# The state-space scan, its gate and its output projection as side items of the experts' loop

### What is the reference?

```python
# experts (dense: every expert sees every token)
w = normalised(max(softmax(x @ Wg + bg) - 0.125 * sigmoid(x @ Wt + bt), 0))
h = gelu(einsum('td,edf->etf', x, W1) + b1[:, None, :])      # 8 experts, 512 hidden
out = einsum('te,etd->td', w, einsum('etf,efd->etd', h, W2) + b2[:, None, :])

# state-space block
z, xBC, dt = split(u @ W_in.T)                 # 256, 512, 4 columns
xBC = silu(causal_depthwise_conv(xBC, conv_w, conv_b))       # 4 taps
x, B, C = split(xBC); dt = softplus(dt + dt_bias); A = -exp(A_log)
def step(h, inp):                              # over the tokens; 4 heads of 64, state 128
    dA_t, dtx_t, B_t, C_t = inp                # dA = exp(dt * A), dtx = dt * x
    h = h * dA_t[:, :, None, None] + dtx_t[..., None] * B_t[:, None, None, :]
    return h, einsum('bhpn,bn->bhp', h, C_t)
y = (scan(step) + D * x) * silu(z)
out = (y / sqrt(mean(y * y) + eps) * norm_w) @ W_out.T
```

### Which lines change?

Each engine walks one numbered list of slots: slots 0 to 127 are the pairs of the experts' loop, and the slots from 130 follow it. Tables give every slot its side items. Tiles 0 to 11 are scanned, gated and (tiles 0 to 7) projected out inside the loop; the last group's projection, tiles 12 to 15 and the outputs of tiles 8 to 15 follow. Both sequences' tiles now go one after another, not side by side. The side items share two PSUM banks inside the loop. The two later blocks are gone. The inverse roots of these norms are powers on GpSimd, not square roots on ScalarE; the products behind tanh are on VectorE, not GpSimd; for tiles 12 to 15 the skip term is a product on TensorE. The diff is cut to its core.

```diff
+    def fold_eps(self, dve):
+        dve.wait_ge(self.var_ready, 1)
+        dve.tensor_scalar(self.var[:], self.var[:], 1.0 / DIM, EPS, ALU.mult, ALU.add).then_inc(self.var_ready, 1)
+    def pool_power(self, pool, minus_half):
+        pool.wait_ge(self.var_ready, 2)
+        pool.tensor_tensor(self.rstd[:], self.var[:], minus_half[:, 0:self.tiles], ALU.pow).then_inc(self.rstd_ready, 1)
+    def vector_scale(self, dve, src, dst):
+        dve.wait_ge(self.rstd_ready, 1)
+        for t in range(self.tiles):
+            dve.tensor_scalar(dst[:, t, :], src[:, t, :], self.mean[:, t:t + 1], self.rstd[:, t:t + 1],
+                              ALU.subtract, ALU.mult).then_inc(self.applied, 1)
...
+        OUTS = ((0, 4), (4, 8), (8, 12), (12, 14), (14, 16))
+        SKIP_BY_PE = 12
...
+        def item(p, kind, n, part=0, wait=1):
+            while len(PE_AT.get(p, ())) == 2:
+                p += 1
+            put(PE_AT, p, kind, n, part)
+            if kind in ("w", "u", "conv", "z", "sums", "seg", "tok", "yT"):
+                put(ACT_AT, p + wait, "take", (kind, n, part))
+            else:
+                name = {"dt": "raw", "carry": "carried", "intra": "finish_y", "wo": "w_out", "out": "add_out"}[kind]
+                put(DVE_AT, p + wait, name, n)
+            return p
...
+        def prepare(j, p):
+            p = item(p, "seg", j)
+            if j in (*range(1, 11), 13, 14):
+                put(ACT_AT, p + 1, "triangles", j + 1)
+            p = item(p + 1, "tok", j)
+            put(DVE_AT, p + 2, "mixes", j)
+            put(POOL_AT, p + 2, "inputs", j)
+        def finish(j, p):
+            item(p, "carry", j)
+            p = item(p + 1, "intra", j)
+            put(POOL_AT, p + 2, "gates", j)
...
+        def output(q, p):
+            put(ACT_AT, p, "square", q)
+            item(p, "yT", q, 0)
+            item(p, "yT", q, 1)
+            put(DVE_AT, p + 1, "square_sums", q)
+            put(POOL_AT, p + 2, "power", q)
+            item(p + 2, "out", q)
+        prepare(0, 83)
+        prepare(1, 85)
+        for j in range(7):
+            finish(j, 87 + 4 * j)
+            prepare(j + 2, 89 + 4 * j)
+        finish(7, 115)
+        for j in (8, 9, 10):
+            prepare(j + 1, 117 + 4 * (j - 8))
+            finish(j, 119 + 4 * (j - 8))
+        item(96, "wo", 0)
+        put(DVE_AT, 96, "diagonals", 0)
+        project(2, 1, 97)
+        output(0, 106)
+        output(1, 121)
...
+        finish(11, 130)
+        item(133, "u", 3)
+        item(134, "dt", 2)
+        put(ACT_AT, 136, "step_exp", 2)
+        for c in range(C_CONV_CHUNKS):
+            item(135 + c, "conv", 3, c)
+            put(DVE_AT, 136 + c, "convolve", 12 + c)
+            if c:
+                put(DVE_AT, 136 + c, "silu", 10 + c)
+        put(DVE_AT, 136, "softplus", 2)
+        item(138, "z", 3, 0)
+        item(139, "z", 3, 1)
+        put(ACT_AT, 140, "last_hyper", 0)
+        item(139, "sums", 2)
+        item(140, "yT", 2, 0)
+        item(142, "yT", 2, 1)
+        put(DVE_AT, 140, "silu", 14)
+        for n, (name, arg) in enumerate((("hyper", 11), ("triangles", 12), ("hyper", 12), ("triangles", 13), ("hyper", 13),
+                                         ("hyper", 14))):
+            put(ACT_AT, 140 if n < 4 else 141, name, arg)
+        put(POOL_AT, 141, "last_silu", 0)
+        put(ACT_AT, 143, "square", 2)
+        prepare(12, 141)
+        prepare(13, 143)
+        put(DVE_AT, 144, "square_sums", 2)
+        put(POOL_AT, 145, "power", 2)
+        finish(12, 145)
+        item(147, "out", 2)
+        prepare(14, 147)
+        finish(13, 149)
+        prepare(15, 151)
+        finish(14, 153)
+        put(ACT_AT, 156, "square", 3)
+        put(DVE_AT, 157, "square_sums", 3)
+        put(POOL_AT, 158, "power", 3)
+        finish(15, 155)
+        item(157, "yT", 3)
+        item(159, "out", 3)
+        item(160, "yT", 4)
+        put(ACT_AT, 160, "square", 4)
+        put(DVE_AT, 161, "square_sums", 4)
+        put(POOL_AT, 162, "power", 4)
+        item(163, "out", 4)
...
+        def side_bank_of(i):
+            return 6 + i % 2 if i < IN_LOOP else BANKS_AFTER[(i - IN_LOOP) % 8]
...
+                def token_inputs(j):
+                    x = tok[j % 2][:, 0:C_INNER].rearrange("p (h e) -> p h e", h=C_HEADS)
+                    wide = [P, C_HEADS, C_HEAD]
+                    after(pool, "tok", j)
+                    if j >= 2:
+                        pool.wait_ge(side_ready, SIDE_AT["intra", j - 2, 0] + 1)
+                    pool.tensor_tensor(dtx[j % 2][:], x, t.dt[:, j, :].unsqueeze(2).broadcast_to(wide), ALU.mult).then_inc(dtx_ready, 1)
+                    pool.wait_ge(dtx_ready, 2 * j + 1)
+                    after(pool, "sums", DT_SET[j])
+                    pool.tensor_tensor(dtx_end[j % 2][:], dtx[j % 2][:], t.decay[:, 2, j, :].unsqueeze(2).broadcast_to(wide),
+                                       ALU.mult).then_inc(dtx_ready, 1)
+                    if j >= SKIP_BY_PE:
+                        return
+                    if j >= 2:
+                        pool.wait_ge(gated, j - 1)
+                    pool.tensor_tensor(skipped[j % 2][:], x, t.skip[:].unsqueeze(2).broadcast_to(wide), ALU.mult).then_inc(skip_ready, 1)
+                def gates(j):
+                    gate = t.gate[:, j, :]
+                    y = chunk_y[j % 2]
+                    pool.wait_ge(y_ready, j + 1)
+                    if j < SKIP_BY_PE:
+                        y = skipped[j % 2]
+                        pool.wait_ge(skip_ready, j + 1)
+                        pool.tensor_tensor(y[:], y[:], chunk_y[j % 2][:], ALU.add).then_inc(y_used, 1)
+                        pool.wait_ge(y_used, j + 1)
+                    if j < 12:
+                        pool.wait_ge(silu_done, GATE_SILU[j] + 1)
+                    else:
+                        pool.wait_ge(last_gate, 2)
+                    pool.tensor_tensor(gate, y[:].rearrange("p h e -> p (h e)"), gate, ALU.mult).then_inc(gated, 1)
...
+                def segment(j, part, bank):
+                    pe.wait_ge(strict_ready, C_HEADS * (j + 1))
+                    for h in range(C_HEADS):
+                        mm = pe.matmul(ps[:, bank, h * P:(h + 1) * P], strict[j % 2][:, h, :], t.tri_le[:], start=True, stop=True)
+                    return mm
+                def turn_tokens(j, part, bank):
+                    pe.wait_ge(silu_done, TOKEN_SILU[j] + 1)
+                    for k in range(3):
+                        pe.transpose(ps[:, bank, k * P:(k + 1) * P], t.conv[:, k, j * P:(j + 1) * P], g.ident[:])
+                    return pe.matmul(ps[:, bank, 3 * P:], t.conv[:, 2, j * P:(j + 1) * P], t.conv[:, 3, j * P:(j + 1) * P],
+                                     start=True, stop=True)
+                def carry(j, part, bank):
+                    pe.wait_ge(state_zero, BATCH)
+                    pe.wait_ge(state_ready, 2 * j)
+                    pe.wait_ge(dtx_ready, 2 * j + 2)
+                    pe.matmul(ps[:, bank, 0:C_INNER], t.conv[:, 3, j * P:(j + 1) * P],
+                              state[j // SEQ_TILES][:].rearrange("p h e -> p (h e)"), start=True, stop=True)
+                    return pe.matmul(ps[:, bank, C_INNER:], tok[j % 2][:, 2 * P:3 * P],
+                                     dtx_end[j % 2][:].rearrange("p h e -> p (h e)"), start=True, stop=True)
+                def intra(j, part, bank):
+                    pe.wait_ge(mix_ready, j + 1)
+                    for h in range(C_HEADS):
+                        mm = pe.matmul(ps[:, bank, h * C_HEAD:(h + 1) * C_HEAD], mix[j % 2][:, h, :], dtx[j % 2][:, h, :],
+                                       start=True, stop=j < SKIP_BY_PE)
+                        if j >= SKIP_BY_PE:
+                            if h == 0:
+                                pe.wait_ge(diag_ready, 2)
+                            half = slice(h % 2 * C_HEAD, (h % 2 + 1) * C_HEAD)
+                            mm = pe.matmul(ps[:, bank, h * C_HEAD:(h + 1) * C_HEAD], t.conv[:, h // 2, j * P:(j + 1) * P],
+                                           skip_diag[:, h // 2, half], start=False, stop=True)
+                    return mm
...
+                for p in range(LAST):
+                    if p < SLOTS:
+                        up(*divmod(p, PAIRS))
+                    if B_AHEAD <= p < SLOTS + B_AHEAD:
+                        down(*divmod(p - B_AHEAD, PAIRS))
+                    if p in beside:
+                        work, n = beside[p]
+                        work(n)
+                    for item in PE_AT.get(p, ()):
+                        side(item)
...
+                    elif kind == "seg":
+                        if n >= 2:
+                            act.wait_ge(side_ready, SIDE_AT["intra", n - 2, 0] + 1)
+                        act.activation(mix[n % 2][:].rearrange("p h k -> p (h k)"), src, ACT.Exp).then_inc(copied, 1)
+                    elif kind == "tok":
```

(143 more changed lines are left out.)

690 lines of the change are left out of this document (271 added, 419 removed).

### What did one profiled run look like?

One profiled execution on the slowest core, in us unless ns is written; L12 is line 12 of the kernel. 1 busy time (PEld: TensorE's weight loads), 2 busy tenths in 40 slices (PEclk: granted clock), 3 DMA queues, 4 the chain that ended last, 5 costly groups with the idle time before them and its releaser, 6 DMA issues. The chain is left out here.

```text
span 1184.1 us, 20991 instructions
## 1 busy us (share of the span) xinstructions
PE 971.3 (82%) x7890; PEld 627.8 (53%) x7890; DVE 748.3 (63%) x1305; ACT 628.3 (53%) x936; POOL 393.7 (33%) x429
## 2 busy tenths in 40 slices
PE   5547888888699999999845864789897987989887
PEld 4212333332277767777535764356676553666655
DVE  3868888873232212256565875689985657998753
ACT  2304766768554334656446723666564347756432
POOL 0011322332200000019242880375681135667402
PEclk8957999999889999999966987899999899999979
DMA  4331110002300000000000001111111100121101
GB/s 143 110 104 29 40 39 9 2 2 79 85 1 1 1 1 1 1 1 1 1 0 1 0 5 62 37 24 40 37 38 37 59 1 19 29 48 38 29 1 36
DMA packets 29009, 35.22 MB, mean 30 GB/s; under 512 B 9839, under 2 KB 19183, under 8 KB 28655
## 3 DMA queue, kind: packets, MB, share of 16 engines
q1 hardware_dynamic: 26836, 29.78, 9.3%
q10 hardware_dynamic: 2080, 4.19, 1.2%
HBM read 21.58 MB, written 4.19 MB: 22 GB/s over the span
## 5 line engine op out<-in xcount | busy, mean ns | idle before, releaser
L646 ACT ACTIVATE hd_probs<-hd_ring 128x1024 f32<-128x1024 f32 (+1 forms) x192 | 148.1, 814 | 86.4 <-PE hd_ring L579 84.3
L1004 PEld LDWEIGHTS moe_ps<-early_moe_w,moe_hidden 128*128 128x128 f32 x1024 | 133.1, 192 | 57.6 <-issue 55.9
L1154 ACT ACTIVATE moe_hidden<-moe_ps,moe_b 128x512 f32<-128x512 f32 x128 | 87.2, 686 | 119.7 <-PE moe_ps L993 119.5
L1242 DVE SCALAR_TENSOR_TENSOR all_x<-moe_ps,moe_weight,all_x 128x128 f32<-128x128 f32 x128 | 36.0, 344 | 160.5 <-PE moe_ps L1004 160.5
L1004 PE MATMUL moe_ps<-early_moe_w,moe_hidden 128*128 128x128 f32 x1024 | 133.8, 275 | 0.0
L993 PE MATMUL moe_ps<-moe_xT,early_moe_w 128*128 128x512 f32 x256 | 132.1, 602 | 0.0
L1915 POOL TENSOR_TENSOR la_turned<-la_qk,loc_turn 128x512 f32<-128x512 f32 x64 | 102.3, 1621 | 69.9 <-PE la_A L1989 64.5
L664 DVE TENSOR_REDUCE hd_block_max<-hd_ring 128x2 f32<-128x1024 f32 x96 | 115.8, 1218 | 15.1 <-PE hd_ring L558 8.1
L898 POOL TENSOR_SCALAR moe_th<-moe_th 128x1024 f32<-128x1024 f32 (+1 forms) x12 | 29.3, 2439 | 249.6 <-ACT moe_th L1127 249.6
L558 PE MATMUL hd_ring<-att_ka,att_qa 48*128 48x512 bf16 (+3 forms) x384 | 66.4, 360 | 35.5 <-PEq L57 19.4
L528 POOL TENSOR_SCALAR_AFFINE_SELECT hd_probs<-hd_probs 128x256 f32<-128x256 f32 x128 | 50.6, 405 | 134.4 <-ACT hd_probs L646 133.2
(11 more groups left out here) (335 smaller groups left out, 2115.8 us busy)
## 6 DMA issues: line engine op xcount, KB each, us to landing
la_v_before<-la_v SPq DMA_DIRECT2D x60, 130.0 KB, 2.3
att_parts<-prj_parts SPq DMA_DIRECT2D x24, 128.0 KB, 2.4
att_qa<-att_parts SPq DMA_DIRECT2D x96, 32.0 KB
early_moe_w<-L_ffn_W ACTq DMA_DIRECT2D x1, 2048.0 KB, 9.4
loc_turn<-c_local_turn SPq DMA_DIRECT2D x2, 1024.0 KB, 6.1
att_ka<-att_parts SPq DMA_DIRECT2D x16, 96.0 KB
loc_wqkv<-L_ffn_wqkv SPq DMA_DIRECT2D x6, 256.0 KB, 3.0
att_ka<-att_parts SPq DMA_DIRECT2D x16, 64.0 KB
```

The source lines that it names most:

```text
L646: act.activation(probs[:, n // 2 % A_PROBS, :, p, 0:w], ring[:, buf, :, 0:w], ACT.Exp).then_inc(free[buf], 1)
L1004: mm = pe.matmul(ps[:, EO + e % 2, tl * P:(tl + 1) * P], hidden[:, k % 4, tl * P:(tl + 1) * P], g.moe_w2[:, e, c, :], start=(c == 0 and tl ...
L1154: act.activation(hidden[:, k % 4, :], ps[:, k % 4, :], ACT.Gelu_apprx_tanh, bias=b1[:, e, c:c + 1]).then_inc(gelu_done[k % 4], 1)
```

### What were the times without the change?

| what | before |
|---|---|
| median of 3 runs | 1186.51 us (1185.11 to 1186.64) |
| profiled execution | 1185.85 us |
| its span | 1184.1 us |
| mean granted TensorE clock | 0.92 |
| TensorE busy | 971.3 us (82%) |
| VectorE busy | 748.3 us (63%) |
| ScalarE busy | 628.3 us (53%) |
| GpSimd busy | 393.7 us (33%) |

### What did the forecast say?

The prediction took TensorE to bound the experts' loop and chains of waits the stretch behind it. From 1186.5 us it took 75, added 46 of TensorE work and 9 of stalls: 1166.5 us, predicted as 1166, range 1147 to 1184.

### Did it help?

The kernel now needs 2.6% less time.

| | kernel before | changed kernel |
|---|---|---|
| median of 4 runs each | 1185.81 us (1184.79 to 1186.64) | 1154.67 us (1153.09 to 1155.89) |
| ratio, with 95% interval | 1 | 0.9737 (0.972 to 0.9754) |
| span of the profiled execution | 1184.1 us | 1152.9 us |
| mean granted clock | 0.92 | 0.935 |

The changed kernel is 31.1 us faster. The forecast was 1166 us, a gain of 20 us. Only the stretch from the first Gelu of the experts' loop to the last residual add of the output projection differs in kind. The local layers are the local attention and the MLP behind it, which the change leaves alone.

What follows compares the result with a forecast made beforehand.

Steps and rivals of the forecast that it cites:

- Anything given to TensorE in the loop lengthens it: In the experts' loop TensorE sets the pace, 0.86 ns a column; the added tiles, outputs and step sizes cost 46 us.
- 9 us of stalls: In the loop, allowed because a four-pair tile period holds 8.1 us of ScalarE in bursts longer than the two-pair lead.
- ScalarE is the tight spot: In the loop each tile adds 2.7 us of ScalarE work plus two table loads, 2.6 us, between Gelu and Exp.
- 71 us stay behind the loop: Tail for the last 512 tokens: about 37 us projection, convolution and softplus, four tiles at 6 us, 10 us last output.
- The first decay mask as the border of the projection: Behind the loop, projection, convolution and softplus were taken to run from 584 to the first decay mask at 628.4 us.
- the removed 146 us: Last Gelu at 583.8 to last output product at 729.8 us; only a 71 us tail stays, giving back 75 us.
- The slower outcome, 1203 us: Loads and waits stop TensorE about 3 us beyond the allowance, clock falls, tail stays near 85 us; slower had chance 0.10.

### Why was the prediction right in direction, near in size and wrong in its reason?

The main cause: the 31 us come from shorter work behind the loop, not from hiding the scan in the loop. With the same new code, but scan, gating and outputs of tiles 0 to 11 moved back behind the loop, the kernel took 1155.24 us, against 1154.67 us for the changed kernel and 1185.2 us for the one before. With all outputs last as well it took 1158.21 us. So some 27 of the 31 us remain when the last projection, the scan and the outputs all stand behind the loop. From the first Gelu of the loop to the last residual add the traces show 396.6 us before, 367.1 changed, 370.1 with the scan behind, and 373.2 with the outputs last too: 23 of the 29.5 us of this stretch are there without any overlap, and 4.6 us of that last kernel's 27 lie in the local layers, where nothing was edited.

- **"Anything given to TensorE in the loop lengthens it", at 0.86 ns a column, 46 us, plus 9 us of stalls.** The size was right: the loop grew by 54.8 us, 47.1 of TensorE's work and 7.7 of gaps. That the stalls came near 9 us was luck, as their reason was another (next point). The rule is at most two thirds right once the scan is in the loop: 10.5 us of repeated segment products there lengthened it by 6.8 us and the kernel by 4.3 us.
- **"ScalarE is the tight spot", for its table loads between Gelu and Exp.** The loads are there as forecast, 1.283 us each; the changed kernel has 19 ahead of Gelus where the kernel before has 5. This was wrong as the main reason of the stalls. With 22 loads, 28 us of ScalarE, taken out by tanh in place of Exp, the loop fell from 304.3 to 303.2 us, TensorE's gaps in it from 8.7 to 6.2 us, and the kernel by about 3 us. What makes the other 5 us of added gaps stays open. The Trainium skill, "ScalarE: Activation LUTs", section on what a table load costs, gives about 1283 ns for the load and a drain beside it; the trace agrees on the load, and no run here shows the drain as a cost of its own. The same page, "Table sets", has tanh in exp's set; the changed kernel agrees, with a tanh at 660.8 us and an exponential at 663.2 us without a load between.
- **"71 us stay behind the loop".** It was 62.8 us. Split at the last silu and the last gate product, the projection, convolution and silus took 35.6 us (forecast 37, set without a working under the 44 us of the kernel before), the four tiles 23.3 (forecast 24), and the last output 3.9 (forecast 10). The output is the term that was mis-sized: the last four tiles are projected out in two pairs, and only the second pair's work follows the last gate product. The tail gives 8.2 of the 11.8 us of the miss. The stretch taken away was 147.1 us to the last add, not 146 (1.1), the stalls were smaller (1.3), the start of the loop (0.5), the local layers (1.2) and the kernel before (0.7) came out shorter, and TensorE's added work was 1.1 us more than 46.
- **The first decay mask as the border of the projection.** This reading misled, though the number came out. In the changed kernel the first masks of the last tiles are ready at 665 us, and the first turn of tokens waits for the silus until 674.5 us. What sets the stretch is VectorE's chain: with two of three convolution taps left out there (6.2 us of VectorE) the kernel took 1148.85 us, 5.8 us less.
- **The unspoken step: what the removed 146 us were worth.** The prediction priced the move alone, as if the scan's time went away only by moving under something, and gave the rewriting no term of its own. That step failed. In the kernel before, the stretch was long by its staging, and the new code cut it from 147.1 to 118.4 us with nothing of the scan moved into the loop. The columns that the loop then took on cost as much as the same tiles cost behind it: 49.6 us in the loop against 52.6 us outside in the traces, and 0.6 us of difference in the kernel's median.

Where those 28.7 us lie was followed as far as the runs went. By the traces 7.9 us are in the output stage, 17.0 us at the start of the scan, and 3.8 us in the rest. In the kernel before, with the outputs done group by group and not all sums first, the kernel took 1176.14 us, 9.0 us less, of which 4.7 show in the stage itself. With step sizes and softplus for the last four tiles only, it took 1180.73 us, 3.9 us less. The new code does these for the other tiles in the loop, and with the scan moved out its loop is 5.2 us longer than before (254.7 against 249.5 us), for that and its kin. The largest part is the start of the scan. In the kernel before 26.6 us pass from the start of the last silu (626.5 us) to the first gate product (653.1 us), against 9.6 us in the new code. The first 12.0 us of them reach the first copy of turned tokens, which begins at 638.5 us: a block border, masks, segments, exponentials, more masks and two copies, one after another.

```profile
628.44 2.45 ACT L1520 ACTIVATE ch_strict<-ssx_tri_gt,ssx_dtA 128x128 f32<-128x128 f32 x8 [2.76 <-PEq L57]
...
636.42 1.14 ACT L1527 ACTIVATE ch_turned<-ssx_conv 128x512 f32 x2
...
638.46 0.60 ACT L1532 ACTIVATE ch_tok<-ch_tok_ps 128x512 f32<-128x512 f32 x1 [0.90 <-PE ch_tok_ps L1488]
```

In the changed kernel the masks and segments are made under the convolution, and the first copy follows the last silu by 2.2 us (673.7 to 675.9). From the first copy to the first gate product it is 14.6 us in the kernel before, where each step takes a tile of both sequences and GpSimd does the next step's inputs before the first gates, and 7.4 us in the new code with the outputs last. This part, 17.0 us in all, is read from the traces and was not tried alone, so the start of the scan as the largest cause within the rewriting is likely and not shown. What the single edits saved need not add up.

The slower outcome, 1203 us, needed table loads and waits that stop TensorE for 3 us beyond the allowance, a falling clock and a tail of 85 us. Its parts do not give that time as written: 14 us more tail and 3 us more in all make about 1184 us, and 3 us in each of twelve tiles about 1217 us. None of them came: the clock stayed at 1.00 in the loop, the gaps were 8.7 us in all, and the tail was 62.8 us.

### What carries over to other kernels?

When serial stages behind a busy loop are spread into it, compare with the same new code placed behind the loop: what a full engine charges for the work can equal what the work costs outside, and the gain may then lie in the rewriting. Look for the serial order inside the stages first: all sums before any product, start-up of a scan after the last of its inputs, a step for all tiles where the tail needs four. Judge the start of a stage by what its first real consumer waits for, not by its first instruction.

### What did the runs show of the hardware?

A load of ScalarE's table took 1.283 us every time. In this loop, where TensorE works two pairs behind the Gelus, most of that is hidden: 22 loads taken out (28 us of ScalarE) shortened TensorE's gaps by 2.5 us and the kernel by about 3 us, at most 7.6.

A small instruction of VectorE can last as long as GpSimd's beside it. With the small softplus in the kernel before, one of 16 elements took 2.20 us while GpSimd multiplied two 1024-element tiles, and the two ended within 0.1 us of each other (614.58 and 614.55 us); in the changed kernel it took 0.17 us beside an idle GpSimd. The seven steps of softplus's series took 4.63 us (64 elements) in the kernel before and 1.43 us (16 elements) in the changed one. It is not so for every instruction: in the same run one of 16 elements took 0.17 us at 611.07 us, inside a GpSimd instruction with one input (609.34 to 612.11 us). The changed kernel pays too, in the chain of VectorE that its last tiles wait for. A silu of 512 elements took 2.86 us beside GpSimd's silu product for the last group's gate, the one of these products that stays on GpSimd, and 0.69 us at 673.7 us, when that was done:

```profile
664.76 2.52 POOL L1157 TENSOR_TENSOR ssx_gate<-ssx_gate,moe_hidden 128x1024 f32<-128x1024 f32 x1
664.98 2.86 DVE L1679 SCALAR_TENSOR_TENSOR ssx_conv<-moe_xn,ssx_conv 128x512 f32<-128x512 f32 x1
```

The Trainium skill, "GPSIMD Engine Reference", specifications, says that the two engines share their SBUF interfaces, with contention for VectorE instructions that read two SBUF inputs or run in a two-port mode. The trace agrees for this silu, which reads two inputs. For the 16-element instruction, which has one tensor input, it shows the slowing, but not whether it ran in a two-port mode.

The granted clock fell to 0.57 from 660 to 680 us, where TensorE was busy 10.4 of 20 us, and stood at 1.00 from 592 to 640 us in the kernel with the scan moved behind the loop, where it was busy 38.9 of 48 us.
